# Loading the input through two DMA queues, with the small constants behind it, in a two-layer attention kernel

## The diff under test

Each quarter of x gets a semaphore of its own. The two quarters of k = 0 stay on SyncE's DMA queue, followed by wqkv as before; the two quarters of k = 1 are issued by ScalarE, on its queue, ahead of the four small loads that stand there. The statistics of a quarter wait for that quarter alone, not for the pair.

```diff
-        s_x = [sem(f"s_x{k}") for k in range(KT)]
+        s_x = [[sem(f"s_x{k}{n}") for n in range(2)] for k in range(KT)]
...
         @block.sync
         def _(sp):
-            for k in range(KT):
-                for n in range(2):
-                    sp.dma_start(y[:, k, n * HALF:(n + 1) * HALF], x_v[:, k, n * HALF:(n + 1) * HALF]).then_inc(s_x[k], 16)
+            for n in range(2):
+                sp.dma_start(y[:, 0, n * HALF:(n + 1) * HALF], x_v[:, 0, n * HALF:(n + 1) * HALF]).then_inc(s_x[0][n], 16)
             sp.dma_start(wqkv[:, :, :], qkv_wT.rearrange("(k p) o -> p k o", p=P)).then_inc(s_wqkv, 16)
...
         @block.scalar
         def _(act):
+            for n in range(2):
+                act.dma_start(y[:, 1, n * HALF:(n + 1) * HALF], x_v[:, 1, n * HALF:(n + 1) * HALF]).then_inc(s_x[1][n], 16)
             for dst, src in ((gavg[:, :], gavg_in), (gnw[:, :], gn_w), (gnb[:, :], gn_b), (qkvb[:, :], qkv_b)):
                 act.dma_start(dst, src).then_inc(s_norm_const, 16)
...
                 if what == "BN":
                     k = e[1]
-                    dve.wait_ge(s_x[k], 32)
                     for n in range(2):
+                        dve.wait_ge(s_x[k][n], 16)
                         s = dve.bn_stats(bst[:, k, n, :], y[:, k, n * HALF:(n + 1) * HALF])
                     s.then_inc(s_bn, 1)
```

## What the kernel has to compute

```python
# layer 0: group norm (32 groups), qkv projection, 8 heads of 32 channels, projection, residual
g = xr.reshape(B, NUM_GROUPS, -1)
mu = g.mean(axis=-1, keepdims=True)
var = g.var(axis=-1, keepdims=True)
h = ((g - mu) * jax.lax.rsqrt(var + EPS)).reshape(B, C, T)
h = h * gn_w[:, None] + gn_b[:, None]
qkv = jnp.einsum('oc,bct->bot', qkv_w, h) + qkv_b[:, None]
...
w = jnp.einsum('bct,bcs->bts', q * scale, k * scale)
w = jax.nn.softmax(w, axis=-1)
a = jnp.einsum('bts,bcs->bct', w, v).reshape(B, C, T)
out = jnp.einsum('oc,bct->bot', proj_w, a) + proj_b[:, None]
x = xr + out
# layer 1: one head, 32-channel q and k, 256-channel v
energy = jnp.einsum('bno,bom->bnm', q, k)
attn = jax.nn.softmax(energy, axis=-1)
out = jnp.einsum('bcj,bij->bci', v, attn)
return gamma * out + x
```

## Where the time went without the edit

| | |
|---|---|
| time, median of 3 runs | 252.1 us (242.44 to 253.48) |
| profiled execution, span of its slowest core | 240.8 us |
| spans of the 8 cores there | 236.4 to 240.8 us |
| busy: TensorE, VectorE, ScalarE, GpSimd | 89%, 78%, 44%, 58% |
| loads of x: each, median from issue to landing | 256 KB, 6.6 us |
| load of wqkv: from issue to landing | 768 KB, 10.4 us |
| loads of gavg, gnw, gnb, qkvb: from issue to landing | 3.9, 6.2, 7.4, 8.2 us |
| granted TensorE clock, 12 to 14, 14 to 18, 18 to 20, 20 to 22 us | 0.67, 0.50, 0.62, 1.00 |

### Its profile

How to read it: one execution, slowest core, us unless ns; L and a number is a source line. 1 busy time by engine, 2 the same in 40 slices (tenths; PEclk the granted TensorE clock), 3 DMA queues, 4 the chain that set the end, 5 groups by cost and what they waited for, 6 DMA issues and landing times.

```text
span 240.8 us, 3587 instructions; the slowest of 8 cores (236.4 to 240.8 us)
## 1 busy us (share of the span) xinstructions
PE 213.7 (89%) x1315; PEld 137.5 (57%) x1315; DVE 188.9 (78%) x285; ACT 106.1 (44%) x194; POOL 138.6 (58%) x81
## 2 busy tenths in 40 slices
PE   8289999299899999999993899999899999999692
PEld 8284665176545444556442555473354679999592
DVE  0562688169999999998999976999966689999832
ACT  2042422057265128665882367756400275952000
POOL 8950828005999956999799997237000016795200
PEclk9958999859999999999999599999999999999957
DMA  5840788634210000000000000000000000001011
GB/s 111 247 144 11 158 214 206 167 77 108 68 46 0 1 7 1 0 3 3 1 0 0 4 0 0 3 3 0 0 3 0 0 3 1 0 3 46 26 61 44
DMA packets 8161, 10.65 MB, mean 44 GB/s; under 512 B 2832, under 2 KB 4880, under 8 KB 8144
## 3 DMA queue, kind: packets, MB, share of 16 engines
q1 hardware_dynamic: 6496, 7.48, 11.6%
q0 software_dynamic: 1072, 2.89, 4.9%
q10 hardware_dynamic: 576, 0.07, 0.2%
HBM read 3.02 MB, written 1.05 MB: 17 GB/s over the span
## 4 chain that ended last, share of the span: by engine, by line
PE 56%; DVE 26%; issue 9%; DMA 5%; SPq 2%; DVEq 0%
PE st L468 10%; PE work L519 10%; DVE acc L918 9%; DVE mpart L769 7%; PE pv L498 6%; PE work L610 6%; PE pv L480 6%; DVE qs L926 5%; DMA y<-in_x 3%; PE work L577 3%; PE work L618 2%; PE work L550 2%; PE work L571 2%; PE pv L444 2%; PE work L542 2%
## 5 line engine op out<-in xcount | busy, mean ns | idle before, releaser
L651 ACT ACTIVATE probs<-st 128x512 f32<-128x512 f32 x144 | 79.0, 603 | 52.4 <-PE st L468 44.2
L769 DVE TENSOR_REDUCE mpart<-work 128x1 f32<-128x512 f32 x128 | 79.6, 679 | 8.5 <-PE work L519 8.2
L743 POOL TENSOR_TENSOR acc<-acc,probs 128x1024 f32<-128x1024 f32 x28 | 70.5, 2539 | 1.7
L468 PE MATMUL st<-qs,ks 128*128 128x512 f32 x128 | 49.4, 447 | 5.4 <-DMA qs<-mrow 5.4
L519 PE MATMUL work<-ks,qs 128*128 128x512 f32 x128 | 48.5, 443 | 0.8
L743 POOL TENSOR_TENSOR acc<-probs 128x1024 f32<-128x1024 f32 x8 | 21.9, 2754 | 31.8 <-ACT probs L651 31.8
L468 PEld LDWEIGHTS st<-qs,ks 128*128 128x128 f32 x128 | 24.3, 199 | 26.5 <-ACT probs L651 15.7
L918 DVE TENSOR_TENSOR acc<-acc,probs 128x1024 f32<-128x1024 f32 x20 | 38.2, 1929 | 0.6
L519 PEld LDWEIGHTS work<-ks,qs 128*128 128x128 f32 x128 | 24.5, 197 | 18.3 <-DVE mpart L769 11.2
L480 PE MATMUL pv<-probs,vt 128*32 128x512 f32 x256 | 33.5, 603 | 0.0
L753 POOL TENSOR_TENSOR acc<-probs 128x1024 f32<-128x1024 f32 x4 | 10.0, 2512 | 36.9 <-ACT ks L653 36.9
(11 more groups left out here) (88 smaller groups left out, 241.9 us busy)
## 6 DMA issues: line engine op xcount, KB each, us to landing
y<-in_x SPq DMA_DIRECT2D x4, 256.0 KB, 6.6
qs<-part_hi SPq DMA_DIRECT2D x16, 64.0 KB, 2.0
qs<-part_lo SPq DMA_DIRECT2D x16, 64.0 KB, 2.0
ks<-attn POOLq DMA_DIRECT2D x8, 128.0 KB, 4.6
qs<-attn SPq DMA_DIRECT2D x16, 64.0 KB, 2.0
out<-attn SPq DMA_DIRECT2D x4, 256.0 KB, 2.2
ks<-part_lo POOLq DMA_DIRECT2D x7, 128.0 KB, 4.4
wqkv<-in_qkv_wT SPq DMA_DIRECT2D x1, 768.0 KB, 10.4
```

The costliest lines, as they stand in the source:

```text
L468: mm(bank, ks[g][:, j, blk * P:(blk + 1) * P], qs[g][:, c, j, :], start=True, stop=True).then_inc(s_st, 1)
L651: last = nc.scalar.activation(probs[:, n % PRING, part], bank, ACT.Exp)
L743: pool.tensor_tensor(a, first, probs[:, n % PRING, :], ALU.add).then_inc(s_addp, 1)
L769: last = dve.reduce_max(mpart[:, TB * j + tb, half:half + 1], bank, AX.X)
```

## On the chip

New time over old: 1.0115, so slower.

| | before | after |
|---|---|---|
| median of 13 runs each, side by side | 243.38 us | 245.69 us |
| lowest | 242.25 us | 243.63 us |
| ratio after to before | | 1.0115, 95% interval 1.0083 to 1.0147 |
| profiled execution, slowest span | 240.8 us | 242.0 us |

Both kernels also have runs near 250 us and above, in which one die runs at a lower granted clock; the ratio leaves them out. The change costs 1.15%, about 2.8 us (0.0115 of 242.3). The prediction was 242.8 us (242.4, plus 0.3 for a later start, rounded up), with a range from 239.8 to 253.0.

What follows compares the result with a forecast made beforehand. The prediction took the start as a latency chain, whose shift reaches the end nearly whole because TensorE is busy 89% of the span. It summed 242.4 +0.3 for the start to about 242.8 us, range 239.8 to 253.0.

Steps and rivals of the forecast that it cites:

- x complete near 7 to 8 us, statistics done near 9: Kernel start: x on two queues completes near 7 to 8 us, statistics near 8.5 to 9, up to 2.5 us sooner.
- The wait for x becomes a wait for the small loads: At aggregation: small loads, queued behind half of x, land near 11.8; aggregation moves from 11.56 to about 11.9.
- the start's term: Kernel start, at aggregation: +0.3 us, added to the lowest time before.
- earlier landing gives nothing: Load of the large weight at the start: needed only after the filler matmuls, so landing sooner gains nothing.
- Behind aggregation everything shifts with it: From aggregation through G2 and filler matmuls to the first projection: all move along with aggregation, by +0.3 us.
- The sum: Whole kernel: 242.4 us, the lowest time before, +0.3 for the start, about 242.8 us.
- The strongest way to the other side: At aggregation: small loads land by 9.5 and don't hold it, start gains 2 us, 240.4 us; no separate chance given.
- A shift of the start passes to the end nearly whole: From start to end of the kernel: a shift carries through nearly whole, TensorE being busy 89% of the span.

Runs made afterwards that it cites:

- the first four experiments: Changed kernel with var_eps in another form 1.0046, memsets in pieces 1.0024, small loads ahead of x 1.0168; kernel before with that var_eps form 0.9961.

## Review

### Why the prediction was wrong

**The measured outcome.** The change made the kernel 1.15% slower, about 2.8 us; forecast was a start 0.3 us later. The main cause is a stall of one small VectorE instruction behind a GpSimd memset, set off by small loads that land late because the weight is transferred beside them. In the changed kernel the four small loads that aggregation needs land at 11.5 to 13.7 us over the cores of its profiled execution (9.4 to 10.9 before). Seven of eight cores then come to the addition of epsilon to the variance (a tensor_scalar from SBUF to SBUF, 0.17 us where it is not held) while GpSimd's last memset, from 12.20 to 15.71, is running, and it ends only with the memset; before, two cores did. h starts at 19.27 there and at 15.7 to 16.5 otherwise. With only that instruction written in a form that isn't held, the ratio to the kernel before fell from 1.0115 to 1.0046; with only the memsets cut into pieces of 0.95 us it fell to 1.0024 (0.9998 to 1.0050). With only the weight's load, and the constants behind it, held back until the small loads were in, it fell to 0.9996 (0.9980 to 1.0013). That removes the late loads; the stall is then behind the memset before, which ends at 12.14, and h starts as early as it did before the change.

**x complete near 7 to 8 us, statistics done near 9.** Right: on the slowest core they ended at 9.20 instead of 11.52, over the cores at 8.6 to 11.2.

**The wait for x becomes a wait for the small loads, and this takes the gain back.** Right in kind, too small in size. I put the last small load midway between 10.5 and 13, near 11.8, and aggregation at 11.9; on the slowest core it started at 13.03, and at 11.6 to 13.8 over the cores. That is 1.1 us too little, so the start's term was +0.3 where +1.5 was due at aggregation. The weight was treated as something whose earlier landing gives nothing. It does give nothing, but it is paid for: it was issued at 1.67 instead of 2.61 and landed 9.2 us after issue instead of 10.4, so at 10.9 instead of 13.0, and the small loads went the other way, from 10.4 to 12.9. With the four small loads issued ahead of ScalarE's half of x, that half of x was the late part instead (ratio 1.0168), so the order on that queue is not the remedy.

The Trainium skill says in DMA: Bandwidth & Descriptors, Queues, rings and completion order, that each DMA engine takes turns between the queues it has work for, a packet at a time. The runs agree in so far as the small loads landed near 8.4 instead of 12.9 on the slowest core once SyncE's queue had no weight to offer; the turns themselves are not to be seen in them.

**Behind aggregation everything shifts with it.** This is the step that failed most. A delay of aggregation, forecast as 0.3 us, was to reach h, the first projection and the end unchanged. The sum held nothing of what GpSimd was doing meanwhile. Between aggregation and h stands the addition of epsilon, which ran only between GpSimd's memsets; they end at 12.14 and 15.71. So a shift of the start isn't carried over, it is rounded up to the next gap: 1.5 us later at aggregation became 3.2 us later at h on the slowest core. From h on things did shift together: the ten filler matmuls (twenty records) started 3.2 us later and the first projection too (21.05 for 17.83). The trace before already had the stall. Two of its cores aggregated at 12.10 and 12.03 and had a var_eps of 3.32 and 3.38 us, with h at 19.27. I read only the slowest core, which had slipped through at 11.87 in 0.29 us.

The Trainium skill has the mechanism in SBUF — State Buffer, Who interferes with whom: a tensor_scalar can run in a mode that needs the port pair shared with GpSimd, and whoever starts first keeps the pair for its whole instruction; an instruction with two SBUF inputs only collides with a GpSimd instruction that reads. The rows agree: the tensor_scalar from SBUF lasted up to 3.42 us and ended with the memset, the scalar_tensor_tensor with two SBUF inputs took 0.16 us during a memset, whose row shows no input, and a tensor_scalar that reads PSUM also took 0.16 us.

**The strongest way to the other side.** It was that the small loads do not hold aggregation, land by 9.5, and the start gains 2 us, for 240.4 us. With the weight held back they did land at 7.2 to 9.4, and nothing was gained (0.9996): the gain of 2.2 us at aggregation was lost in the wait for the memset that ends at 12.14. So this rival had the same fault as the sum.

**A shift of the start passes to the end nearly whole.** Right: in the kernel before, two cores with granted clocks of 0.952 and 0.951 started h 2.8 us apart and had spans 2.7 us apart. But the start alone does not say which core is slowest: the slowest core before had an early h and a granted clock of 0.937.

**What stays open.** The granted clock moves with the start, and no run holds it apart. Over all cores of the runs that the ratios compare its mean was 0.946 with the change. It was 0.951 in the kernel before (in the runs beside the first four experiments), 0.950 with the memsets in pieces and 0.952 with the weight held back. In the profiled executions h is on the mean 2.0 us later, while the slowest core of those runs loses 2.8, so part of the loss may come by the clock. Both the loss and the lower mean went away when an experiment moved the start back. The semaphore for each quarter was not tried alone, but it was there in the run with the weight held back, which lost nothing. The weight was not held back without the constants behind it. The experiment with the other form of var_eps ran beside the kernel before but not beside the changed kernel, so the split of the 1.15% into 0.69 for the stall and 0.46 for the delay is good to some tenths of a per cent (the interval of 1.0046 is 1.0002 to 1.0090).

### What to carry to other kernels

Before summing a latency chain, lay the other engines' long instructions beside it: here a short SBUF-to-SBUF tensor_scalar was held for nearly the whole length of a GpSimd memset, and the profile shows that as a long duration, not as a wait. Times on such a chain come in steps, so read all cores: the ones that just missed a gap show the price before any change is made. And moving a load to a second queue also moves up what stood behind it. Here that was a large transfer that nobody needed yet, and what was needed first landed late until a wait held the large one back.

### What the runs showed that I had not expected

- A VectorE tensor_scalar on 128x2 numbers took from 0.17 to 3.42 us, depending on where in GpSimd's memset of 32x4096 numbers (3.51 us) it began; the longest was with the weight held back, where it began at 8.75 in a memset that had begun at 8.63.
- With the memset cut in four pieces of 0.95 us the same instruction lasted 1.00 us at most.
- The four small loads, 69 KB in all, were in at 7.2 to 9.4 us over the cores with the weight held back, and at 11.5 to 13.7 us with the weight beside them.
